# An RK4 scan with split float16 products: where a guess's cube and one high part are made

### What does this kernel compute?

```python
def _derivative(q, p, drive, coupling, bias):
    i_couple = jnp.tanh(q) @ coupling.T
    dq = q - q ** 3 / 3.0 - p + drive + i_couple + bias
    dp = EPSILON * (q + ALPHA - BETA * p)
    return (dq, dp)
...
dq1, dp1 = _derivative(q, p, drive, coupling, bias)
dq2, dp2 = _derivative(q + 0.5 * DT * dq1, p + 0.5 * DT * dp1, drive, coupling, bias)
dq3, dp3 = _derivative(q + 0.5 * DT * dq2, p + 0.5 * DT * dp2, drive, coupling, bias)
dq4, dp4 = _derivative(q + DT * dq3, p + DT * dp3, drive, coupling, bias)
q_next = q + DT / 6.0 * (dq1 + 2 * dq2 + 2 * dq3 + dq4)
p_next = p + DT / 6.0 * (dp1 + 2 * dp2 + 2 * dp3 + dp4)
```

### What was edited?

`both_hi` becomes a float16 copy of 3 q2, made by ScalarE in the second stage behind that stage's square, in place of a copy of `q_both` in the third; `both_lo` is still `q_both` less the high part. The square of `guess41` moves on ScalarE from the second stage behind the third stage's tanh and square, and `cube_hi[1]` moves on VectorE from ahead of the third stage's `th_lo` to behind `r3_q`. `both_lo` stands ahead of `p_guess`. A semaphore goes. TensorE's program is the same.

```diff
@@ ScalarE @@
                 act.wait_ge(act_ready, now)
                 tanh(1, q_act)
                 squared(1, q_act)
+                act.wait_ge(q2_ready, now)
+                nc.scalar.activation(both_hi[:, :], q2, ACT.Copy, scale=3.0 / SHORT_UNIT)
                 act.wait_ge(r2_ready, now)
                 short(1, r2_q[:, :])
-                act.wait_ge(guess41_ready, now)
-                guess_squared(1, guess41[:, :])
 
                 act.wait_ge(coupled[1], now)
                 tanh(2, state[1])
                 squared(2, state[1])
+                act.wait_ge(guess41_ready, now)
+                guess_squared(1, guess41[:, :])
                 nc.scalar.activation(hi41[:, :], guess41[:, :], ACT.Tanh, scale=down_third).then_inc(hi41_ready, 1)
                 less_cube(1, now)
-                act.wait_ge(q_both_ready, now)
-                nc.scalar.activation(both_hi[:, :], q_both[:, :], ACT.Copy, scale=1.0 / SHORT_UNIT).then_inc(both_hi_ready, 1)
@@ VectorE @@
                 axpy(p_sum2[:, :], q2, NEXT_Q[1], p_sum1[:, :]).then_inc(booked[0], 1)
-                dve.wait_ge(guess_square_ready, 2 * now)
-                cube_high(1, guess41[:, :])
 
                 low_tanh(2, hi23, now)
                 cube_low(2, factor2, now)
                 axpy(q_both[:, :], state[1], 2.0, q2).then_inc(q_both_ready, 1)
                 dve.wait_ge(booked[0], 2 * now)
                 axpy(r3_q[:, :], r2_q[:, :], -BACK, state[1]).then_inc(r3_ready, 1)
+                dve.wait_ge(guess_square_ready, 2 * now)
+                cube_high(1, guess41[:, :])
                 axpy(p_sum3[:, :], state[1], NEXT_Q[2], p_sum2[:, :]).then_inc(booked[1], 1)
+                dve.wait_ge(q_both_ready, now)
+                axpy(both_lo[:, :], q_both[:, :], 1.0 / SHORT_UNIT, both_hi[:, :], ALU.subtract).then_inc(both_lo_ready, 1)
                 if now < T:
                     dve.wait_ge(booked[1], now)
                     axpy(p_guess[:, :], guess41[:, :], NEXT_Q[3] / 3.0, p_sum3[:, :]).then_inc(p_guess_ready, 1)
-                dve.wait_ge(both_hi_ready, now)
-                axpy(both_lo[:, :], q_both[:, :], 1.0 / SHORT_UNIT, both_hi[:, :], ALU.subtract).then_inc(both_lo_ready, 1)
```

More of the change, by code:

```diff
@@ L289, in fhn_attention_ffn @@
         q_both_ready = sem("q_both_ready")
-        both_hi_ready = sem("both_hi_ready")
         both_lo_ready = sem("both_lo_ready")
```

### Where does the old version spend its time?

The page is one execution under the profiler, slowest core; times in us unless marked ns, Lnnn a source line. Parts: engine busy times, 40 slices in busy tenths (PEclk is TensorE's granted clock), DMA queues, the critical chain, the costliest instruction groups (busy, mean ns, idle before and its releaser), DMA issues.

```text
span 588.2 us, 34452 instructions
## 1 busy us (share of the span) xinstructions
PE 540.8 (92%) x13399; PEld 488.5 (83%) x13399; DVE 530.1 (90%) x3825; ACT 421.5 (72%) x2782; POOL 119.6 (20%) x450
## 2 busy tenths in 40 slices
PE   3999999999999999999999999999999999998997
PEld 2888888888888888888888888888888886887897
DVE  7999999999999999999999999999999987756775
ACT  3777777777777777777777777777777774356553
POOL 8211121113212321232123212321111113000000
PEclk9999999999999999999999999999999999989999
DMA  5000000000000111100000000000000000000002
GB/s 169 22 22 22 22 22 23 22 22 22 23 22 22 41 40 40 40 4 4 4 4 6 4 3 5 4 4 4 6 4 4 4 4 1 0 1 2 1 1 71
DMA packets 6531, 10.95 MB, mean 19 GB/s; under 512 B 1744, under 2 KB 3040, under 8 KB 6368
## 3 DMA queue, kind: packets, MB, share of 16 engines
q1 hardware_dynamic: 6368, 8.76, 4.9%
HBM read 7.70 MB, written 1.05 MB: 15 GB/s over the span
## 4 chain that ended last, share of the span: by engine, by line
DVE 79%; PE 16%; issue 3%; ACT 1%; DMA 0%; DVEq 0%
DVE cubes L802 12%; DVE th_lo L794 10%; DVE p_sum L789 8%; DVE cube_hi L797 6%; DVE guess L789 5%; DVE r_q L789 5%; DVE p L813 4%; DVE psum L847 4%; DVE p_lo L789 4%; DVE p_guess L789 4%; DVE trace L813 3%; DVE poly L844 3%; DVE curve L834 2%; PE psum L1356 2%; PE psum L1358 2%
## 5 line engine op out<-in xcount | busy, mean ns | idle before, releaser
L1101 PE MATMUL psum<-hi,c_lo 128*128 128x8 f16 x2048 | 156.0, 171 | 2.5 <-DVE c_lo L784 2.5
L1101 PE MATMUL psum<-hi,c_hi 128*128 128x8 f16 x2048 | 155.8, 171 | 0.0
L1101 PE MATMUL psum<-th_lo,c_hi 128*128 128x8 f16 x2048 | 133.6, 173 | 0.5 <-issue 0.4
L1101 PEld LDWEIGHTS psum<-hi,c_lo 128*128 128x128 f16 x2048 | 125.7, 106 | 2.6 <-DVE c_lo L784 2.6
L1105 PE MATMUL psum<-resid,km 128*128 128x16 f16 x1024 | 109.0, 183 | 20.2 <-DVE p_lo L789 2.1
L1105 PE MATMUL psum<-q,km 128*128 128x16 f16 x768 | 111.5, 190 | 12.4 <-DVE q_lo L789 0.5
L1101 PEld LDWEIGHTS psum<-hi,c_hi 128*128 128x128 f16 x2048 | 121.6, 104 | 0.0
L536 ACT ACTIVATE psum<-psum 128x16 f32<-128x16 f32 x512 | 85.9, 168 | 48.1 <-PE psum L1105 35.1
L1105 PE MATMUL psum<-p_hi,km 128*128 128x16 f16 x896 | 113.2, 182 | 0.0
L1105 PE MATMUL psum<-p_lo,km 128*128 128x16 f16 x896 | 113.1, 182 | 0.0
L1101 PEld LDWEIGHTS psum<-th_lo,c_hi 128*128 128x128 f16 x2048 | 94.8, 106 | 12.9 <-issue 0.4
(11 more groups left out here) (210 smaller groups left out, 1728.7 us busy)
## 6 DMA issues: line engine op xcount, KB each, us to landing
w_ffn<-in_w_gate_up_t SPq DMA_DIRECT2D x8, 256.0 KB, 2.7
w_ffn<-in_w_down_t SPq DMA_DIRECT2D x4, 256.0 KB, 2.9
xt<-in_x_tok SPq DMA_DIRECT2D x4, 256.0 KB, 3.0
hm<-in_cond_row SPq DMA_DIRECT2D x4, 256.0 KB, 4.1
out_y<-xt SPq DMA_DIRECT2D x8, 128.0 KB, 1.7
qtok<-in_x_feat SPq DMA_DIRECT2D x1, 896.0 KB, 4.9
ct<-in_coupling_t SPq DMA_DIRECT2D x1, 256.0 KB, 2.8
wqt<-in_wq_t SPq DMA_DIRECT2D x1, 256.0 KB, 5.1
```

Source lines behind the costliest of these rows:

```text
L1101: return mm(state[s][:, m * B:(m + 1) * B], part[:, k, m * P:(m + 1) * P], moving[:, k * B:(k + 1) * B], start=start, stop=stop)
```

### How long did it take before?

| | before |
|---|---|
| median time | 593.28 us |
| profiled execution's own time, span | 590.03 us, 588.2 us |
| PE busy | 540.8 us (92%) |
| DVE busy | 530.1 us (90%) |
| ACT busy | 421.5 us (72%) |
| POOL busy | 119.6 us (20%) |
| granted TensorE clock | 0.997 |
| chain that ended last | DVE 79%, PE 16%, issue 3%, ACT 1% |

### What was expected?

The prediction saw each scan step as a chain of hand-overs between VectorE, TensorE and ScalarE. A gain of 0.05 us less 0.01 us of delay, over 127 steps, is 5.1 us: 593.28 to 588.2 us, range 581.5 to 593.5.

### Did it help?

Slower: a run takes 1.4% more time than it did.

The kernel after takes 598.76 us (median of 4 runs, 598.11 to 603.88) against 591.65 us before (4 runs, 589.59 to 593.28). The ratio of the means is 1.0141 with a 95% interval of 1.0071 to 1.0211: slower.

What follows compares the result with a forecast made beforehand.

Steps and rivals of the forecast that it cites:

- An operation of VectorE just ahead of `th_lo` is delay that can be won: In the scan step read, `cube_hi` starting just ahead of `th_lo` makes it follow its tanh by 0.25 us, not 0.20: 0.05 us delay.
- A slow guess costs more there: Ahead of `th_lo`, steps whose guess is slow (mean 231 ns against 0.16 us for a like operation) gain more, about 0.08 us.
- TensorE's queue limits the gain there: Low products can only follow TensorE's queue for the third and fourth state, however early `th_lo` comes; a clean step gains about 0.03 us.
- A gain of 0.05 us for a step: Gain for a scan step, taken between about 0.03 us for a clean step and about 0.08 with a slow guess.
- 0.01 us of delay for ScalarE's copy: The cubic's high part, now behind `r3_q`, ends near 251.98; ScalarE's copy must precede the next tanh at 252.06, delaying it 0.01 us.
- The copy of 3 q2 and `both_lo`'s place are worth no time: The copy fills a ScalarE gap, `both_lo` fills VectorE's wait between `p_sum3` and `p_guess`; neither is worth time.
- The way to the other side: ScalarE's copy, held by VectorE, delays the fourth stage's tanh 0.07 us, TensorE returns 0.03: 598.4 us; slower by over 1% had chance 0.08.

### Why was the prediction wrong?

The main cause of the slower time: the change puts VectorE's `cube_hi[1]` 0.62 us behind the third stage's tanh, ScalarE's negated copy of it follows at 0.82 us, and the fourth stage's tanh, next in ScalarE's program, at 0.944 us. With the same program but the copy reading a tile that was long done, the tanh came at 0.860 us and the kernel took 589.13 us in place of 598.76. Making `cube_hi[1]` directly behind `cubes`, 0.14 us earlier, gave 587.53 us with the right data.

Point by point:

- **An operation of VectorE just ahead of `th_lo` is delay that can be won.** Right. On average `th_lo` followed the third tanh by 0.231 us before and 0.201 after. (The prediction calls this the second stage; it is the third, as the stages are counted here.)
- **A slow guess costs more there.** Not borne out. In 50 of 97 steps of the kernel before the guess took 0.24 to 0.27 us, and `th_lo` followed the tanh by 0.22 us, sooner than the 0.25 of the step that the prediction read; only the 10 steps with a guess of 0.23 us lost more (0.295). A slow guess cost its time elsewhere, as the point after the next tells.
- **TensorE's queue limits the gain there.** Right. In the run whose copy read other data TensorE's low products started at 256.57, directly behind the product at 256.55, while `th_lo` was written by 256.44 (256.27 + 0.17). The third interval fell from 0.878 to 0.860, a gain of 0.018 us (0.004 of it is a single step of 1.316 us in the trace of before).
- **A gain of 0.05 us for a step.** Nearly right in size, by luck: 0.040 us, from 3.678 to 3.638 in that run. The place that the prediction named gave 0.018; half of the gain came from one that it had not seen. Before the change ScalarE's square of the guess, which waits for VectorE's guess, stood ahead of the third stage's tanh, and in 79 of 98 steps that tanh started only 0.12 to 0.14 us behind the square. In 59 of these the second interval was 0.87 us or more, where it is 0.86 in 91 of 95 steps after; in the eight with the slowest guess (0.35 us and over) it was 0.985 to 0.989. In the step that the prediction read the tanh stood 0.20 us behind the square, as in only 19 of the 98. Moving the square gave 0.020 us in the second interval; putting it back took them away. From the trace of before, ScalarE's wait (100 to 450 us), and one of the eight steps, from the second tanh to the third:

```profile
ACT guess_square L544 <- DVE guess L789: 20.5, 83, 0.4
```
```profile
268.62 0.17 ACT L536 ACTIVATE psum<-psum 128x16 f32<-128x16 f32 x1
...
269.09 0.35 DVE L789 SCALAR_TENSOR_TENSOR guess<-factor,trace 128x16 f32<-128x16 f32 x1
...
269.48 0.22 ACT L544 ACTIVATE guess_square<-guess 128x16 f32<-128x16 f32 x1 [0.35 <-DVE guess L789]
...
269.61 0.17 ACT L536 ACTIVATE psum<-psum 128x16 f32<-128x16 f32 x1
```

- **0.01 us of delay for ScalarE's copy.** This is the step that failed. The prediction put `cube_hi` at 0.64 us behind the tanh, close to the 0.62 measured, and then asked only that the copy go ahead of the next tanh. It did, but not far enough: the copy's start follows that of `cube_hi` by 0.20 us (the 0.17 of its record and 0.03 more), and the tanh follows the copy by 0.12. The sum, 0.62 + 0.20 + 0.12 = 0.94, was to be set against 0.86, at which the tanh would come by itself: 0.084 us. The fourth interval lost 0.018 more, and won it back whenever the hold was gone. So the term was about 0.10 us, ten times its size. For the whole step, from 3.638 without the hold to 3.743 with it, it is 0.105, and the gain of 0.040 less 0.105 is the measured loss of 0.065.
- **The copy of 3 q2 and `both_lo`'s place are worth no time.** Right within the noise: alone they gave a ratio of 1.0014 (0.9987 to 1.0041).
- **The way to the other side.** Named with its cause: 598.4 us by a copy that holds the tanh by 0.07 us, against 598.76 measured. That the times agree so closely is in part luck: the loss was put at 0.04 us for a step and was 0.065, and the sum started from 593.28 us, where the median of before is 591.65 with its fourth run. It was given too little chance, 0.08, though the trace of before holds what the sum needs: in the step just shown ScalarE's square starts 0.04 us behind the end of the guess that it waits for, and the tanh 0.13 us behind the square.

The spacing of 0.12 us is what the sum lacked. The Trainium skill, "ScalarE: Activation LUTs", section "What ACT_TABLE_LOAD costs", says that an activation with immediate scale and bias takes 186 ns and 0.833 ns for each element, and that neighbours overlap by about 93 ns; an estimate from it for 16 elements is 199 - 93 = 106 ns from start to start. The trace of the kernel after agrees roughly for this pair, 0.12 us on average from the copy to the tanh; from a tanh to the square behind it, it was 0.064 to 0.081 us.

### What carries over to other kernels?

Where an engine's program has an operation that waits for another engine, and a critical one behind it, the first must come early enough for the second to start on time, not only start first: add the maker's start, the hand-over and the spacing to the next operation, and compare that with the time at which the next would start by itself (here 0.62 + 0.20 + 0.12 against 0.86 us). The late side product cost nothing here where it was made, but in the queue of the engine that copies it; making it ahead of two small operations in place of behind them was the difference between 587.5 and 598.8 us. The trace of before had the same pattern one stage earlier, a square that waits for a late guess right ahead of a tanh, and it cost 0.02 us for a step there. Read several steps before pricing one: the step that the prediction read was of the rarer kind, and hid half of the gain.

### What was not expected of the hardware?

A held tanh also makes what follows it later: behind the fourth, in the kernel after, ScalarE's square starts 0.065 us after the tanh in place of 0.081 but its record is 0.22 us long in place of 0.19, so that VectorE's `cubes`, which needs it, starts 0.317 us behind the tanh in place of 0.300. This is close to the 0.018 us of the fourth interval, which went when the hold went. With only the guess's square put back, the third tanh, mostly 0.12 us behind that square, shows it too: `cubes` follows it by 0.308 us, where it was 0.301 in the kernel after. Why the record grows was not tested.

The work behind the scan, which the change doesn't touch, took 107.5 to 111.2 us in the six profiled executions, and it was longer where the granted clock in that stretch was lower: 107.5 us at 1.00 (twice), 108.1 at 0.98 (before and after), 110.7 at 0.97, 111.2 at 0.95. In the longest of these, the run whose copy read other data, the clock was at the lower level, 1.2 GHz in place of 2.4, for about 10 us of it, and in that of before for 4. In both, TensorE was busy 93% of the scan ahead of it, at a clock of 1.00, and about 94% of the stretch; why one lost more is open. The 25 runs of before show the same in the whole: 592.8 to 594.1 us where the mean clock was 0.991, 589.0 to 591.2 at 0.996 and over; six of the ten runs whose copy read other data had 0.991, against 7 of those 25. So a scan's gain is read better from the scan's own span than from the end of one execution.
